# Splitting the waits in front of a layer's 32 transposes into two halves, in a four-layer cross-attention kernel

**Profile.** The page is one execution under the profiler, slowest core; times in us unless marked ns, Lnnn a source line. Parts: engine busy times, 40 slices in busy tenths (PEclk is TensorE's granted clock), DMA queues, the critical chain, the costliest instruction groups (busy, mean ns, idle before and its releaser), DMA issues.

```text
span 1410.7 us, 58171 instructions
## 1 busy us (share of the span) xinstructions
PE 1364.9 (97%) x25080; PEld 1053.6 (75%) x25080; DVE 1060.2 (75%) x2281; ACT 997.5 (71%) x2219; POOL 760.4 (54%) x873
## 2 busy tenths in 40 slices
PE   8999999999999999999999999999999999998886
PEld 6777777777777777777777777777777777776664
DVE  2377788777788777788777778677788766867995
ACT  2567776777776777786677776677776766667785
POOL 3255565555565555565455565445565445535795
PEclk9999999999999999999999999999999999999996
DMA  5000011110011101001101010100011100010000
GB/s 146 22 21 27 19 25 28 28 24 26 17 26 26 27 24 27 17 26 27 27 24 27 16 27 25 27 24 21 22 27 27 27 23 17 18 28 16 20 14 12
DMA packets 46000, 36.97 MB, mean 26 GB/s; under 512 B 17072, under 2 KB 41520, under 8 KB 45744
## 3 DMA queue, kind: packets, MB, share of 16 engines
q1 hardware_dynamic: 45328, 32.93, 9.0%
q10 hardware_dynamic: 416, 0.33, 0.1%
HBM read 16.42 MB, written 4.19 MB: 15 GB/s over the span
## 4 chain that ended last, share of the span: by engine, by line
PE 90%; DVE 5%; POOL 2%; issue 2%; ACT 1%; DMA 0%; POOLq 0%
PE psum L906 18%; PE psum L894 16%; PE psum L957 10%; PE psum L975 7%; PE psum L921 7%; PE psum L943 7%; PE psum L995 6%; PE psum L932 4%; PE psum L967 4%; PE psum L1000 3%; PE psum L980 3%; PE psum L913 2%; DVE st L1151 2%; DVE E L1155 1%; PE psum L986 1%
## 5 line engine op out<-in xcount | busy, mean ns | idle before, releaser
L858 POOL TENSOR_TENSOR E<-E,st 128x512 f32<-128x512 f32 x512 | 524.9, 1044 | 458.2 <-DVE st L1163 455.2
L1151 DVE TENSOR_REDUCE st<-psum 128x8 f32<-128x512 f32 x372 | 238.2, 675 | 162.5 <-PE psum L943 162.2
L1064 ACT ACTIVATE E<-E,inv 128x512 f32<-128x512 f32 x384 | 264.3, 719 | 125.6 <-DVE E L1155 121.6
L1160 DVE TENSOR_REDUCE st<-E 128x8 f32<-128x512 f32 x512 | 332.2, 660 | 18.0 <-ACT E L1057 12.3
L1069 ACT COPY E<-psum 128x512 f32<-128x512 f32 x512 | 273.2, 596 | 31.8 <-PE psum L957 31.2
L906 PE MATMUL psum<-wv,cT 128*128 128x374 f32 (+1 forms) x768 | 280.2, 489 | 0.4 <-ACT E L1069 0.2
L894 PE MATMUL psum<-cT,wk 128*128 128x256 f32 x1024 | 244.9, 387 | 4.8 <-DMA wk<-in_L_xattn_Wk 4.8
L1155 DVE TENSOR_TENSOR E<-psum,st 128x512 f32<-128x512 f32 x372 | 239.5, 676 | 1.0
L894 PEld LDWEIGHTS psum<-cT,wk 128*128 128x128 f32 x1024 | 194.6, 193 | 39.7 <-DMA cT<-in_ctx_t 4.7
L854 POOL TENSOR_TENSOR E<-E,st 128x512 f32<-128x512 f32 x140 | 144.7, 1045 | 102.7 <-DVE st L1145 101.1
L906 PEld LDWEIGHTS psum<-wv,cT 128*128 128x128 f32 x768 | 136.7, 189 | 62.6 <-issue 2.5
(11 more groups left out here) (56 smaller groups left out, 1507.8 us busy)
## 6 DMA issues: line engine op xcount, KB each, us to landing
KB<-K SPq DMA_DIRECT2D x1536, 8.0 KB
cT<-in_ctx_t SPq DMA_DIRECT2D x32, 256.0 KB, 2.8
xq<-in_x_t SPq DMA_DIRECT2D x32, 128.0 KB, 2.6
out<-xT SPq DMA_DIRECT2D x30, 128.0 KB, 1.7
wk<-in_L_xattn_Wk SPq DMA_DIRECT2D x3, 256.0 KB, 5.3
wv<-in_L_xattn_Wv SPq DMA_DIRECT2D x2, 374.0 KB, 6.0
wq<-in_L_xattn_Wq SPq DMA_DIRECT2D x1, 512.0 KB, 6.2
wo<-in_L_xattn_Wo SPq DMA_DIRECT2D x1, 512.0 KB, 4.1
```

The source lines that it names most:

```text
L858: e.tensor_tensor(E3, E3, wide(stat[s][u][:, 16:24]), ALU.mult).then_inc(g_nrm.sem, 1)
L1064: e.activation(E[s][u][:, :], E[s][u][:, :], ACT.Exp, scale=inv[s][:, u // 2:u // 2 + 1]).then_inc(a_exp.sem, 1)
L1151: e.tensor_reduce(stat[s][u][:, 0:8].rearrange("p (r h) -> p r h", r=2), scores_of[g, l, u], AX, ALU.max).then_inc(d_max.sem, 1)
L1160: e.tensor_reduce(stat[s][u][:, 8:16], heads(E[s][u][:, :]), AX, ALU.add).then_inc(d_sum.sem, 1)
```

**Timings so far.**

| what | value |
|---|---|
| time, median of three runs | 1411.5 us (1410.38 to 1412.32) |
| the profiled execution's own time | 1412.46 us |
| its span | 1410.7 us |
| TensorE busy | 1364.9 us (97%) |
| VectorE, ScalarE, GpSimd busy | 1060.2 (75%), 997.5 (71%), 760.4 us (54%) |
| share of the chain that ended last | TensorE 90%, VectorE 5%, GpSimd 2% |

**Computes.**

```python
def layer0(x, ctx):                      # x 128x64x128, ctx 128x64x256
    q, k, v = x @ Wq, ctx @ Wk, ctx @ Wv # 16 heads of 64
    probs = softmax(q @ k.T / 8 + col_bias)
    return (probs @ v) @ Wo + bo + x

def layer123(x, ctx):
    xn = rmsnorm(x) * norm_w
    q, k, v = xn @ wq, ctx @ wk, ctx @ wv  # 16 query heads, 4 key/value heads, of 8
    probs = softmax(q @ k.T / sqrt(8))
    return x + (probs @ v) @ wo
```

**Change tried.**

`before[st]` keeps, for each bank of a step, the evictions that must be past. Step `t` no longer waits for all four banks and all four units at its head. It waits for the first two of each, issues sixteen transposes, waits for the other two of each, and issues the other sixteen. All other steps wait as they did. In the groups 30 and 31 a step has one half only.

```diff
-            before[st] = [ev for i in at for ev in held[i]]
+            before[st] = [held[i] for i in at]
...
+        def emptied(w, old):
+
+            for evictor, kinds in ((a_ev, ON_ACT), (a_et, ("et",)), (a_se, ("se",)), (d_ev, ON_DVE), (d_add, ("add",)),
+                                   (d_sub, ("sub",))):
+                evs = [ev for ev in old if ev[0] in kinds]
+                if evs:
+                    w.wait_ge(evictor, *evs)
+
         def tensor_program(e):
...
-                for evictor, kinds in ((a_ev, ON_ACT), (a_et, ("et",)), (a_se, ("se",)), (d_ev, ON_DVE), (d_add, ("add",)),
-                                       (d_sub, ("sub",))):
-                    old = [ev for ev in before[st] if ev[0] in kinds]
-                    if old:
-                        w.wait_ge(evictor, *old)
+                if kind != "t":
+                    emptied(w, [ev for evs in before[st] for ev in evs])
...
                 elif kind == "t":
                     w.wait_ge(l_ident, "ident")
-                    w.wait_ge(g_nrm, *[("nrm", g, l, 2 * p + r) for p in halves(g, u) for r in range(2)])
                     for n, p in enumerate(halves(g, u)):
+                        emptied(w, before[st][2 * n] + before[st][2 * n + 1])
+                        w.wait_ge(g_nrm, ("nrm", g, l, 2 * p), ("nrm", g, l, 2 * p + 1))
                         for r in range(2):
                             for k in range(4):
                                 for i in range(2):
```

**Forecast.** The prediction took TensorE to bound the kernel almost everywhere, busy for 1364.9 of 1410.7 us. From 1411.5 us it took off 0.3 us of gain and added 0.6 us for waits: 1411.8 us, range 1409.8 to 1415.5 us.

**Effect.** New time over old: 0.9965, so close to no change.

| | before | after |
|---|---|---|
| median, 9 runs each | 1411.5 us (1409.88 to 1413.62) | 1407.11 us (1402.28 to 1409.35) |
| ratio after to before | | 0.9965, 95% interval 0.9955 to 0.9976 |
| the profiled execution's own time | 1412.46 us | 1404.53 us |
| its span | 1410.7 us | 1402.7 us |

The change gains 4.4 us, or 0.35%.

What follows compares the result with a forecast made beforehand.

Steps and rivals of the forecast that it cites:

- The change gains time only where TensorE stood idle in front of a step: Transposes of groups 0 to 29: an earlier start gains only where TensorE idled before a step, so the gain is small.
- Direct gain of at most 0.6 us, likely 0.3 us: In front of the transposes, 130 to 1290 us: two waits for GpSimd's normalising, 0.6 us together, of which likely half goes.
- The time put down to issue stays: In front of the transposes: 6.3 us put down to issue are not waits for units or banks, and should stay.
- Waits in the middle of a step cost almost nothing, 0.6 us in the sum: Middle of 120 steps: already met waits cost about 0.01 us each, 1.2 us together, or nothing; 0.6 us was added.
- The strongest way to the other side: Middle of 120 steps: several waits lose 0.05 us each, 6 us, giving 1417.5 us; chance 0.17 for slower by over 0.2%.

**Why the prediction was wrong.**

The main cause of the measured 4.4 us is the wait for the third and fourth PSUM bank. A step of transposes fills four banks. Standing at the head of the step, the wait held TensorE's sequencer (the part that reads the instructions and runs ahead of the matmul array) for 0.87 us and more while the array was still busy with the long matmuls in front. TensorE's instructions come in packets of 256, and where one packet ends and the next isn't there yet, TensorE stands still. At the four such borders compared, the sequencer asked for the next packet 0.8 to 2.5 us later relative to the work, and the short matmuls of the layer-0 scores behind the transposes ran out of instructions. The change puts that wait behind sixteen transposes. With the bank wait alone put back at the head, and the instructions at the places that they have after the change (to within one of 50,600 in the steady part), the kernel took 1413.24 us against 1412.73 us of the kernel before beside it (ratio 0.9997, 0.9987 to 1.0008). With the wait for the units alone put back it took 1407.56 us (ratio 0.9962, 0.9949 to 0.9975), the whole gain. Idle time in the scores was 6.7 us before and 0.7 us after, 4.5 us with the bank wait at the head and 1.2 us with the unit wait there.

The bank wait doesn't explain every stall that went away. Four of the eight idle times in the scores before, 4.5 of the 6.7 us and the two longest among them, did not come back with the bank wait at the head. They depend on where the borders of the packets fall, which the change moves too. New stalls at other borders made up for them: with both waits at the head and the borders of the changed kernel, the time was no better than before. So the net gain hangs on the bank wait, while the list of single stalls is a mixture of both.

- **"The change gains time only where TensorE stood idle in front of a step."** This step failed. It is true of the array, but the wait is carried out by the sequencer, which runs ahead of it. The step of transposes at 396.12 us had no idle time in front of it in the profile before, and the wait for its banks had still held the sequencer until 395.90 us, 0.22 us ahead of the first transpose. Without the bank wait at the head the sequencer was through 1.05 us ahead of it. The price was paid more than 3 us later, in another step, under the name "issue".
- **Direct gain of at most 0.6 us, likely 0.3 us.** Nothing speaks against its size. The two direct waits for GpSimd, 0.6 us together, went away with the change and came back when only the wait for the units was put back at the head. The kernel then took 1407.56 us against 1407.77 us of the changed kernel beside it, too small a difference to measure 0.3 us by.
- **"The time put down to issue stays."** It was judged by the transposes alone. There it held: 6.3 us before, and 5.4 us and one more idle time of 1.6 us in a step after. The same list of waits had 6.7 us of issue in front of the layer-0 scores, the first row of it, and the prediction left that row out. It was these 6.7 us that fell to 0.7 us, and that was the term that the sum put at nothing. That issue waits cut a step in its middle, where nothing is waited for, was read rightly as not a wait for data; the conclusion that no change of waits can move them was wrong.
- **Waits in the middle of a step cost almost nothing, 0.6 us in the sum.** Not contradicted: a step of 32 transposes takes 1.20 us with and without them. With met waits in the middle and everything still waited for at the head, the kernel took 1.7 us more than before, with -0.1 to 3.5 us in the interval. That doesn't resolve 0.6 us.
- **The strongest way to the other side, 6 us slower by met waits in the middle.** It didn't come about: the same interval ends at 3.5 us.

After the result the first theory was that the 55 added wait instructions move the borders of the instruction blocks to better places. It fell: with all waits at the head again but the instructions at the same places (to within one in the steady part), the kernel took 1413.87 us against 1412.19 us of before (ratio 1.0012, 0.9999 to 1.0025). Positions do decide which borders stall. With the whole stream of the kernel before shifted by 64 instructions, and that of the changed kernel by 88, the times were 1413.71 and 1415.37 us, but the first matmul was also 3.1 and 5.7 us late. So what a good position is worth, and whether the split gains as much at every position, wasn't measured.

**What to carry to other kernels.**

On a TensorE-bound kernel, read idle time put down to issue, in the middle of steps of short matmuls, as a shortage of instructions, and look at what holds the sequencer some 3 us earlier (at the four borders compared, the held wait of the kernel before ended 3.1 to 3.4 us ahead of the stall). A wait that is met before the array needs it can still be too early in the stream: place each wait directly in front of the first instruction that needs it, above all ahead of a dense run of short matmuls. Read every row of the list of waits, also those of steps that the change doesn't touch. And don't add up the stalls that vanished between two profiles as the change's gain: put the wait back at the same positions, and see which of them return.

**What the runs showed of the hardware that was not expected.**

- The instructions of TensorE arrive in packets of 16 KB, and at a stall the stream resumes 2.2 to 3.0 us after the record of the last packet begins, in all eight profiled executions. Of 109 gaps over 0.54 us between the starts of two matmuls (125 to 1275 us), 105 stand at the border of two blocks. The other four are matmuls at half clock. The 128 layer-0 scores of one step use up a block in 2.1 us; by the 0.21 us between two matmuls of 128x256, 128 of those would take 27 us for one.
- Some stalls at a border were followed by a loss of clock. The granted clock fell to 0.50 (1.2 GHz) for 3.4 us four times between 125 and 1275 us in the eight traces, each time 0.4 to 1.4 us after TensorE resumed from a stall of 1.64 to 1.93 us. Before, the matmuls concerned took about 1.6 us longer. Three other stalls of 1.81 to 1.84 us had no such fall behind them, and what decides it was not settled.
- By this the Trainium skill's remark that fetching is mostly hidden ("Runtime: NRT & Kernel Launch", "Instruction fetch mechanics") holds for this kernel's long matmuls and not for its short ones: single borders cost 0.5 to 2.1 us.
- Met wait instructions one behind the other are not free in the sequencer: in both kernels with added waits they follow each other at about 0.11 us. The 64 and 88 at the start made the first matmul only 3.1 and 5.7 us late, because it would have waited for a weight until 4.77 us anyway.
- The same kernel scatters by 7 us (1402.28 to 1409.35 us). Two of its traces, 7.0 us apart in span, differ by two stalls of 1.6 and 1.8 us in the layer-0 product with the values and by one fall of the clock. Why the same border stalls in one execution and not in the next was not settled.
